# A separate program for the first slot of a gated graph network

### What does this kernel compute?

```python
h = max(layernorm(x), 0)                  # per node, over the 256 features
for _ in range(3):
    a = adj @ h                           # per graph; av = concat([a, a])
    z  = sigmoid(av @ w3.T + b3 + h @ u3.T + bu3)
    r  = sigmoid(av @ w4.T + b4 + h @ u3.T + bu3)
    hv = tanh(av @ w5.T + b5 + (r * h) @ u5.T + bu5)
    h  = (1 - z) * h + z * hv
out = x + h
```

### What was edited?

Slot 0 leaves the common program and gets its own, interleaved with the preparation of the matrices:

- Group 0 of `x` is loaded graph by graph (two halves), and the order of the loads changes. Its statistics, its scale and its split into `nat_hi` and `nat_lo` are done by halves. `nat_hi` comes straight from `x_in` through one Relu with scale and bias; VectorE makes `centred` (normalised, not yet cut at zero), and `nat_lo` is max(`centred`, 0) - `nat_hi`. TensorE transposes `centred` into the banks `cand_ps`, and the Relu is applied on the way out.
- TensorE aggregates graph by graph, all products with `nat_hi` ahead of those with `nat_lo`, and `turn_mat(2)` to `turn_mat(5)` stand between the products of slot 0. 24 more transposes of the identity are issued (`keep_warm`).
- GpSimd folds the weights, each in four pieces of 128x128, and sums the biases; for the first two groups it does only the power of the layernorm chain, the rest of it is on VectorE.
- Group 1 is normalised inside slot 0 and goes to its transposed form through DRAM (`turn_first(1, 1)`) as before, but now ahead of the slot loop.
- In slot 1 the tanh of slot 0 stands ahead of the `hi` of group 1's first state, and the `lo` parts of that state and of the aggregate stand ahead of the block transposes.

Cut to its core:

```diff
 # sync: loads
-            load_x(0, 0)
-            load_mat("u3")
+            for b in range(GB):
+                sp.dma_start(x_in[0][:, NC * b:NC * (b + 1)], x_groups[0][:, b]).then_inc(first_x_loaded[b], 16)
+            load_mat("w4")
             load_mat("w3")
+            load_x(1, 1)
...
 # gpsimd
+            def fold(m):
+                pool.wait_ge(mat_loaded[m], 16)
+                for c in range(2):
+                    for half in range(2):
+                        near = slice(P * half, P * (half + 1))
+                        far = slice(D + P * half, D + P * (half + 1))
+                        ins = nc.gpsimd.tensor_tensor(rows[m][:, c, near], rows[m][:, c, near], rows[m][:, c, far],
+                                                      ALU.add)
+                ins.then_inc(folded_sum, 1)
...
+            for b in range(GB):
+                first_inv_std(b + 1, 0, range(NC * b, NC * (b + 1)))
+            for m in folded:
+                fold(m)
+            first_inv_std(GB + 1, 1, range(RC))
+            sum_biases()
...
 # scalar
             mat_hi(0)
+            first_nat_hi(0)
             mat_hi(1)
-            normalise(0, 0)
-            first_rows_hi(0, 0)
-            mat_hi(2)
+            first_nat_hi(1)
             for c in range(KC):
                 act.wait_ge(h0_turned, c + 1)
-                nc.scalar.activation(first_state(0, c), by_quadrant(agg_ps[c][:]), ACT.Copy).then_inc(h0_t_saved, 1)
-            act.wait_ge(h0_t_saved, 2)
-            first_state_hi(0)
-            for n in range(3, len(MATS)):
-                mat_hi(n)
+                nc.scalar.activation(state_hi[0][:, c], cand_ps[c][:], ACT.Relu).then_inc(state_hi_done, 1)
+            save_agg_hi(0)
+            mat_hi(2)
+            mat_hi(3)
+            save_shared(0)
...
 # vector
-            layernorm_stats(0, 1)
-            dve.wait_ge(stats_done, 1)
-            layernorm_mean_var(0)
-            fold("w4")
+            for b in range(GB):
+                dve.wait_ge(first_x_loaded[b], 16)
+                first_mean_var(b + 1, 0, halves[b])
+            first_shift(1, 0, halves[0])
             mat_lo(0)
+            dve.wait_ge(first_scale_done, 1)
+            centre(0)
+            first_shift(2, 0, halves[1])
+            first_nat_lo(0)
+            dve.wait_ge(first_scale_done, 2)
+            centre(1)
             mat_lo(1)
-            fold("w3")
-            first_rows_lo(0, 0)
+            first_nat_lo(1)
...
 # tensor
             pe.wait_ge(identity_set, 1)
+            keep_warm(WARM_TURNS)
             turn_mat(0)
             turn_mat(1)
+            keep_warm(WARM_TURNS)
+            pe.wait_ge(mat_hi_set, 1)
+            first_aggregate_hi(0)
+            turn_first_rows(0)
+            first_aggregate_lo(0)
+            first_aggregate_hi(1)
+            turn_first_rows(1)
+            first_aggregate_lo(1)
             turn_mat(2)
-            pe.wait_ge(h0_done, 1)
-            for k in range(KC):
-                for rc in range(RC):
-                    part = h0_rows[0][:, rc].rearrange("p (f c) -> p c f", c=KC)[:, k]
-                    mm = pe.transpose(agg_ps[k][:, P * rc:P * (rc + 1)], part, identity[:])
-                mm.then_inc(h0_turned, 1)
             turn_mat(3)
+            pe.wait_ge(mat_lo_set, 2)
+            state_product(0, 0)
+            pe.wait_ge(agg_lo_done, 1)
             turn_mat(4)
+            pe.wait_ge(mat_lo_set, 3)
+            reset_product(0, 0)
+            pe.wait_ge(mat_lo_set, 4)
+            reset_product(0, 1)
             turn_mat(5)
+            for o in range(KC):
+                update_product(0, o)
...
```

More of the change, by code:

```diff
@@ L123, in gated_graph_network @@
         x_loaded = [sem(f"x_loaded{s}") for s in range(STREAMS)]
+        first_x_loaded = [sem(f"first_x_loaded{b}") for b in range(GB)]
         residual_loaded = [sem(f"residual_loaded{s}") for s in range(STREAMS)]
@@ L265, in refill @@
                 sp.wait_ge(h0_done, u - 1)
+                sp.wait_ge(nat_hi_done, GB)
                 load_x(u, s)
@@ L285, in slot @@
                     load_residual(STREAMS * i + (j - 3), j - 3, i)
-                if not first:
-                    turn_rows(q - 1)
+                turn_rows(q - 1)
                 if j in (4, 5) and more:
                     turn_first(STREAMS * i + (STREAMS + j - 4), j - 4)
-                if first:
-                    turn_first(1, 1)
-                if last_step and not first:
+                if last_step:
                     store(STREAMS * i + back, back)
+            turn_first(1, 1)
             run_slots(slot, sp)
@@ new lines, in sum_biases @@
+            def sum_biases():
+                pool.wait_ge(bias_loaded, 80)
+                for gate, (a, b) in enumerate(((0, 1), (2, 1), (3, 4))):
+                    nc.gpsimd.tensor_tensor(gate_bias[:, gate], bias_cols[:, a], bias_cols[:, b],
+                                            ALU.add).then_inc(bias_set, 1)
+                pool.wait_ge(bias_set, 3)
+                nc.gpsimd.tensor_tensor(gate_bias[:, 3], gate_bias[:, 0], minus_one[:, 0:KC],
+                                        ALU.mult).then_inc(bias_set, 1)
@@ L328, in _ @@
+            first_inv_std(GB + 1, 1, range(RC))
+            sum_biases()
+            with pool.Fori(0, ROUNDS - 1) as i:
                 for s in range(STREAMS):
@@ L360, in update_cand, with save_agg_hi @@
                                          bias=gate_bias[:, 2, c:c + 1]).then_inc(cand_done, 1)
[L362 to L368, removed]
+            def save_agg_hi(q):
                 for c in range(KC):
@@ L371, in slot, with save_shared @@
                     nc.scalar.activation(agg_hi[:, c], agg_ps[c][:], ACT.Copy).then_inc(agg_hi_done, 1)
[L372 to L377, removed]
+            def save_shared(q):
                 for c in range(KC):
@@ L387, in slot, with z_sigmoids @@
                     nc.scalar.activation(rh_hi[:, c], r_gate[:, c], ACT.Copy).then_inc(rh_hi_done, 1)
[L389 to L398, removed]
+            def z_sigmoids(q, c):
+                act.wait_ge(z_mm, count(q, c))
+                nc.scalar.activation(z_gate[:, c], z_ps[c][:], ACT.Sigmoid, bias=gate_bias[:, 0, c:c + 1])
+                nc.scalar.activation(not_z[:, c], z_ps[c][:], ACT.Sigmoid, scale=-1.0,
+                                     bias=gate_bias[:, 3, c:c + 1]).then_inc(z_done, 1)
+            def slot(q, j, i, first, more):
+                s, t = place(j)
+                back, back_t = place(j - 1)
+                last_step = back_t == STEPS - 1
+                u_next = STREAMS * i + (STREAMS + back)
+                update_cand(q - 1)
+                if j == 1:
+                    act.wait_ge(h0_landed, TURN)
+                    first_state_hi(1)
+                save_agg_hi(q)
+                if not last_step:
+                    for c in range(KC):
+                        act.wait_ge(h_done, count(q - 1, c))
+                        nc.scalar.activation(state_hi[back][:, c], h_t[back][:, c], ACT.Copy).then_inc(state_hi_done, 1)
+                save_shared(q)
+                reset(q)
+                act.wait_ge(kept_done, count(q - 1, KC - 1))
+                act.wait_ge(z_cand_done, count(q - 1, KC - 1))
+                z_sigmoids(q, 0)
                 if last_step and more:
@@ L416, in mat_hi, with first_nat_hi @@
                                      ACT.Copy).then_inc(mat_hi_set, 1)
+            def first_nat_hi(b):
+                act.wait_ge(first_scale_done, b + 1)
+                for c in range(NC):
+                    rc = NC * b + c
+                    nc.scalar.activation(nat_hi[0][:, rc], x_in[0][:, rc], ACT.Relu, bias=shift[0][:, rc:rc + 1],
+                                         scale=inv_std[0][:, rc:rc + 1]
+                                         ).then_inc(nat_hi_done if c == NC - 1 else first_nat_hi_done, 1)
             mat_hi(0)
+            first_nat_hi(0)
             mat_hi(1)
-            normalise(0, 0)
-            first_rows_hi(0, 0)
-            mat_hi(2)
+            first_nat_hi(1)
             for c in range(KC):
                 act.wait_ge(h0_turned, c + 1)
-                nc.scalar.activation(first_state(0, c), by_quadrant(agg_ps[c][:]), ACT.Copy).then_inc(h0_t_saved, 1)
-            act.wait_ge(h0_t_saved, 2)
-            first_state_hi(0)
-            for n in range(3, len(MATS)):
-                mat_hi(n)
+                nc.scalar.activation(state_hi[0][:, c], cand_ps[c][:], ACT.Relu).then_inc(state_hi_done, 1)
[3 more added lines that the diff above has]
+            save_shared(0)
+            mat_hi(4)
+            for c in range(KC):
+                act.wait_ge(state_lo_done, c + 1)
+                nc.scalar.activation(first_state(0, c), by_quadrant(cand_ps[c][:]), ACT.Relu).then_inc(h0_t_saved, 1)
+            mat_hi(5)
+            act.wait_ge(first_scale_done, GB + 1)
+            normalise(1)
             act.wait_ge(bias_set, 4)
```

(154 more changed lines are left out.)

89 lines of the change are left out of this document (48 added, 41 removed).

### What does the profiler show before the change?

One profiled execution on the slowest core, in us unless ns is written; L12 is line 12 of the kernel. 1 busy time (PEld: TensorE's weight loads), 2 busy tenths in 40 slices (PEclk: granted clock), 3 DMA queues, 4 the chain that ended last, 5 costly groups with the idle time before them and its releaser, 6 DMA issues.

```text
span 830.5 us, 12022 instructions
## 1 busy us (share of the span) xinstructions
PE 816.1 (98%) x4096; PEld 682.8 (82%) x4096; DVE 671.5 (81%) x1120; ACT 546.3 (66%) x940; POOL 38.0 (5%) x73
## 2 busy tenths in 40 slices
PE   5999999999999999999999999999999999999997
PEld 4788888888888888888888888888888888888886
DVE  5778788788888887888788887887888788887776
ACT  5667756676576766757676667665776667666664
POOL 1001000020001100011000110001100011000000
PEclk9999999999999999999999999999999999999999
DMA  4252343423533244323444334343343443433213
GB/s 164 58 160 88 102 126 101 151 76 101 152 114 114 76 126 152 125 77 93 128 133 126 94 89 145 105 129 106 114 126 101 126 126 99 129 87 112 82 52 101
DMA packets 71740, 92.73 MB, mean 112 GB/s; under 512 B 6576, under 2 KB 63152, under 8 KB 71728
## 3 DMA queue, kind: packets, MB, share of 16 engines
q1 hardware_dynamic: 71168, 91.65, 36.6%
q10 hardware_dynamic: 560, 0.92, 0.3%
HBM read 51.65 MB, written 40.89 MB: 111 GB/s over the span
## 4 chain that ended last, share of the span: by engine, by line
PE 93%; DVE 2%; ACT 1%; DMA 1%; POOL 0%; issue 0%; SPq 0%; DVEq 0%; POOLq 0%
PE cand_ps L616 10%; PE z_ps L616 10%; PE cand_ps L622 10%; PE z_ps L622 10%; PE z_ps L618 10%; PE cand_ps L618 10%; PE r_ps L622 5%; PE r_ps L616 5%; PE r_ps L618 5%; PE agg_ps L643 5%; PE agg_ps L642 5%; PE agg_ps L646 5%; DMA x_in<-in_x_dram 1%; ACT h_rows L341 1%; DMA h_t<-h_scratch 0%
## 5 line engine op out<-in xcount | busy, mean ns | idle before, releaser
L383 ACT ACTIVATE r_gate<-r_gate,gate_bias 128x512 f32<-128x512 f32 x96 | 68.7, 724 | 107.1 <-DVE r_gate L520 107.1
L520 DVE TENSOR_TENSOR r_gate<-r_ps,shared 128x512 f32<-128x512 f32 x96 | 65.3, 686 | 51.9 <-PE r_ps L622 51.8
L371 ACT ACTIVATE agg_hi<-agg_ps 128x512 fp32r<-128x512 f32 x96 | 57.3, 598 | 67.0 <-PE agg_ps L646 67.0
L642 PE MATMUL agg_ps<-adj_hi,nat_hi 128*128 128x256 f32 x384 | 98.6, 280 | 0.0
L643 PE MATMUL agg_ps<-adj_lo,nat_hi 128*128 128x256 f32 x384 | 98.3, 279 | 0.0
L480 DVE TENSOR_TENSOR cand<-z_gate,cand 128x512 f32<-128x512 f32 x94 | 64.7, 688 | 32.8 <-ACT cand L359 30.8
L359 ACT ACTIVATE cand<-cand_ps,gate_bias 128x512 f32<-128x512 f32 x94 | 63.1, 689 | 35.7 <-PE cand_ps L622 35.7
L380 ACT ACTIVATE shared<-z_ps 128x512 f32<-128x512 f32 x96 | 56.8, 593 | 43.9 <-PE z_ps L622 43.9
L529 DVE TENSOR_TENSOR rh_lo<-r_gate,rh_hi 128x1024 fp32r<-128x1024 f32 x48 | 58.8, 1225 | 24.2 <-ACT rh_hi L387 23.7
L616 PE MATMUL z_ps<-agg_hi,w_hi 128*128 128x512 f32 x192 | 75.9, 396 | 0.4 <-ACT shared L380 0.4
L618 PE MATMUL z_ps<-state_hi,u_lo 128*128 128x512 f32 x192 | 76.1, 396 | 0.0
(11 more groups left out here) (118 smaller groups left out, 1827.0 us busy)
## 6 DMA issues: line engine op xcount, KB each, us to landing
h_scratch<-h_blocks SPq DMA_DIRECT2D x248, 128.0 KB, 2.4
h_rows<-h_scratch SPq DMA_DIRECT2D x47, 512.0 KB, 3.3
x_in<-in_x_dram SPq DMA_DIRECT2D x16, 512.0 KB, 5.6
x_out<-in_x_dram SPq DMA_DIRECT2D x16, 512.0 KB, 4.5
h_t<-h_scratch SPq DMA_DIRECT2D x15, 512.0 KB, 3.3
out_dram<-x_out SPq DMA_DIRECT2D x15, 512.0 KB, 3.0
rows_w<-in_L_gnn_w_w_dram SPq DMA_DIRECT2D x2, 512.0 KB, 7.2
rows_w<-in_L_gnn_w_w_dram ACTq DMA_DIRECT2D x1, 512.0 KB, 6.0
```

What stands on the lines that cost most here:

```text
L371: nc.scalar.activation(agg_hi[:, c], agg_ps[c][:], ACT.Copy).then_inc(agg_hi_done, 1)
L383: nc.scalar.activation(r_gate[:, c], r_gate[:, c], ACT.Sigmoid, bias=gate_bias[:, 1, c:c + 1]).then_inc(r_done, 1)
L520: nc.vector.tensor_tensor(r_gate[:, c], r_ps[c][:], shared[:, c], ALU.add).then_inc(r_pre_done, 1)
L642: pe.matmul(dst, nat_hi[s][:, rc, cols_d], hi["adj"][:, c], start=c == 0, stop=False)
```

### How long did it take before?

| | |
|---|---|
| median of three runs | 832.88 us (832.09 to 832.88) |
| profiled execution, its time | 832.35 us |
| its span in the trace | 830.5 us |
| TensorE matmul (PE) busy | 816.1 us, 98% |
| TensorE weight load (PEld) busy | 682.8 us, 82% |
| VectorE (DVE) busy | 671.5 us, 81% |
| ScalarE (ACT) busy | 546.3 us, 66% |
| GpSimd (POOL) busy | 38.0 us, 5% |
| share of TensorE in the chain that ended last | 93% |

### Faster or slower?

New time over old: 0.9953, so close to no change.

The changed kernel takes 828.49 us (median of six runs, 828.13 to 829.69) against 832.70 us (six runs, 832.09 to 832.88): a ratio of 0.9953, 95% interval 0.9942 to 0.9963, or 4.2 us less.

What follows compares the result with a forecast made beforehand. TensorE was taken to bound the kernel, so only the start could move: the first u3 product from 18.85 to 13.3 us, less two matrices at 0.5 us, left 4.5 us off 832.9. Forecast 828.5 us, range 826.5 to 830.8.

Steps and rivals of the forecast that it cites:

- TensorE bounds the kernel and the start decides: From 60 to 800 us TensorE is busy in all 740.00 us, its products unchanged, so only the start can move.
- The first u3 product at 13.3 us: At the start, the shorter preparation of group 0 lets the first product with u3 begin at 13.3 instead of 18.85 us.
- VectorE's queue: Ahead of the first u3 product, the longest queue: shifts, centrings and four splits put the last nat_lo at about 11.8 us.
- Two matrices turned later, 0.5 us each: Two matrices turned ahead of the first u3 product until now come after it, costing about 0.5 us each.
- Bubbles that balance: In slot 0, some new bubbles of the order of those that vanish, where ScalarE and VectorE queues are fuller.
- The sum: Over the whole kernel, the earlier start less the two later matrices leaves 4.5 us: 832.9 - 4.5, about 828.4 us.
- Nearly all of a shift there reaches the end, because no later wait is long enough to swallow it.: After the start, a shift of TensorE's first products carries almost wholly to the kernel's end; no later wait absorbs it.
- The other side: slow folds on GpSimd: At the start, twelve fold pieces at 1.5 us each delay w3, some 4 us later, about 837 us; chance of slower 0.03.
- TensorE slow between waits, 1 to 2 us: At the start, TensorE runs its early products slowly between waits, which takes back 1 to 2 us only.

### Why was the prediction right, and which of its steps missed?

The prediction named 828.5 us, from a first product with u3 that moves from 18.85 to 13.3 us, two turned matrices behind it (1.0 us), and waits that balance. 828.49 us was measured. The main cause is the one it named: group 0 is prepared by a shorter chain (by halves, nat_hi in one step from `x`), so that TensorE's first u3 product begins at 14.02 instead of 18.85 us. With group 0 prepared whole again and the rest as changed, that product begins at 18.92 us and the kernel takes 833.92 us, against 833.16 us of the kernel before, run beside it, so all of the gain is gone (1.3 us of that are aggregating products at a granted clock of 0.50, behind a wait of 4.17 us). Which of the parts of that chain (halves, the direct nat_hi, the aggregate graph by graph) counts most was not separated. That the time was met within 0.01 us is luck: terms were off by up to 0.7 us, and one reason was wrong.

- **TensorE bounds the kernel and the start decides.** This held. It is busy in all 740.00 us from 60 to 800 us in both traces, and the first u3 product fixes the time. Five traced executions had group 0 by halves and slot 1 in the new order: two of the changed kernel, one without the extra transposes, one with w5 and u5 loaded last, one with the folds on VectorE. In this order, that product began at 14.02, 15.21, 15.49, 13.67 and 14.72 us, and the time less this start is 814.45 to 814.48 us in all five.
- **The first u3 product at 13.3 us.** Mis-sized: it measured 14.02 us, and 15.21 in an execution where the second half of `x` landed late (7.92 instead of 6.49 us). VectorE's queue, put as the longest, was estimated well (last nat_lo at 11.8, measured 11.98). What came last was GpSimd: its fold of w3 let the transposes of w3 begin only at 13.60 us, behind a wait of 0.38 us. With w5 and u5 loaded last the folds began 0.81 us sooner, this wait was gone, and the product began at 13.67 us. The folds also slow VectorE's neighbouring work: the second centring took 1.02 us beside the folds and 0.73 with the folds on VectorE.
- **Two matrices turned later, 0.5 us each.** They cost 0.36 us (16.89 to 17.25) and 0.39 us (20.12 to 20.51), 0.75 in all.
- **Bubbles that balance.** From the first u3 product to the first product of slot 2 the kernel before took 51.35 - 18.85 = 32.50 us, the changed one 47.73 - 14.02 = 33.71. Of these 1.21 us, 0.75 are the turned matrices and 0.46 other losses. The recorded waits of TensorE there nearly balance, as forecast: 0.37 and 0.44 us before, 0.53 and 0.39 us after. The remaining 0.35 us lie outside the recorded waits.
- **The sum.** -4.83 + 0.75 + 0.46 = -3.62 us at the beginning of slot 2, and -3.8 in the spans of these two traces (830.5 and 826.7), where -4.5 was forecast; the medians, 832.70 and 828.49 us, differ by 4.2, and the traced execution of the kernel before (832.35 us) was 0.35 us shorter than its median. So the traces show less than the forecast gain: 0.7 us less from the first term and 0.5 from the bubbles, 0.25 more from the matrices.
- **"Nearly all of a shift there reaches the end, because no later wait is long enough to swallow it."** This step failed as an argument, though not in the result. The kernel before has a wait of only 0.44 us in slot 1, but it hangs on group 1's state, which comes through DRAM and lands only 2.2 us sooner (its hi part begins at 31.84 instead of 34.02 us). With the first slot's new program and the old order in slot 1, TensorE stood 1.77 us for the aggregate's lo part and then ran 3.4 us at a granted clock of 0.51, and the kernel took 831.37 us, 1.8 us less than the kernel before, run beside it. The changed kernel saved 4.35 us in the same way, so about 2.6 us were given back. The new order of slot 1, which the prediction did not speak of, lets that part of the gain through.
- **The other side: slow folds on GpSimd.** It was priced at 1.5 us for each of the twelve pieces and 837 us. The twelve took 6.04 us, 0.50 each, so nothing of that size came. But the folds on GpSimd gave nothing either: with them back on VectorE the kernel took 828.00 us, not told apart from the changed 828.48.
- **TensorE slow between waits, 1 to 2 us.** The mechanism is real, and the extra transposes keep most of it off: without them a pair of aggregating products took 0.63 us instead of 0.40, and the kernel 829.73 us, 1.25 us more. They don't keep it off in every execution: in one, with the folds on VectorE, twelve of them took 2.77 us instead of 1.47, the first u3 product began at 14.72 us, and that execution was 1.2 us longer than the median of its kernel.

The parts taken out one by one (group 0 by halves, the new order of slot 1, the extra transposes) cost about 5.1, 2.6 and 1.25 us, more than the 4.2 us of the whole. Each trace without one of them has a stretch, in the first aggregate or in slot 1, in which TensorE's products are spaced about twice as wide, and this loss is counted with each.

### What carries over to other kernels?

Where one engine is busy without a break after the start, a shorter path to its first operands is worth its microseconds one for one, but only up to the next wait that is tied to something which doesn't move along: look in the next stage for what is fed by a transfer, and put what TensorE needs ahead of what waits for that transfer. A short wait in the old profile says what is left over by the old timing, not how much a shift can lose there. A pause of TensorE can cost more than its length (here a pause of 1.77 us was followed by 1.5 us lost to slower products), so price it together with the rate of the products behind it.

### What did the runs show of the hardware?

- The clock after a pause. With the old order in slot 1, TensorE stood for 1.77 us, worked for 1.9 us, and then the granted clock was 0.51 for 3.4 us (the level of 1.2 GHz) although the engine was busy throughout; with group 0 prepared whole, it stood 4.17 us, ran eight transposes, and was then at 0.50 for 2.7 us before it came back to 1.00 (2.4 GHz). Only these two levels last; a window across a change reads between them (0.97). The Trainium skill, "TensorE: Matmul & The Clock Gate", Part 1, has the recorded events of the clock gate at half or full rate only. These traces of one core agree (0.50, 0.51 and 1.00).
- The record and the spacing can differ. Without the extra transposes the granted clock reads 1.00 from 8.3 to 13.6 us, yet products of 256 columns follow each other every 0.21 us, the spacing of the stretch recorded at 0.50, and not every 0.117. The Trainium skill, "TensorE: Matmul & The Clock Gate", warns in the caveats of Part 1 that the gate's recorded events have been seen to be unreliable on trn2. This trace agrees, and the spacing of like products is the safer reading here.
- GpSimd slows VectorE. Two splits of nat_lo took 1.90 us beside GpSimd's folds with group 0 prepared whole, where two such took 1.29 us in the kernel before. The Trainium skill, "GPSIMD Engine Reference", Key points, has the two engines share their SBUF interfaces, with contention when a VectorE instruction has two inputs from SBUF. The 1.90 against 1.29 us agree. Not all such work is slowed alike: the changed kernel's nat_lo, one instruction with two inputs from SBUF, took 0.69 us (first half) and 0.77 us (second half) beside the folds, and 0.69 and 0.68 us with the folds on VectorE. The second centring (1.02 against 0.73 us) reads one tile and two columns of scalars, and was slowed as well.
